# Cross-attention, state-space layer and experts: the kernel's opening put in another order

## The chip, the cores and the metric

The kernel is one launch on the 8 cores of one Trainium2 chip. Each core computes 32 tokens of the output from inputs of its own; no core sends anything to another or waits for one. The metric is the device time of the slowest core, in microseconds. Timed without a profile, the kernel before takes 181.37 us (median of 3 runs, 181.18 to 181.48).

## The reference, cut to what matters

Three layers on x (2 x 128 x 256), each behind a layernorm and added to x:

```
x = x + xattn(layernorm(x), ctx, mask, Wq, Wk, Wv, Wo)     # 16 heads, 8 key/value heads, 2048 context rows
x = x + ssm(layernorm(x), ...)                             # causal conv, state-space scan, gated norm
x = x + experts(layernorm(x), ...)                         # 16 experts, top 2 of the best groups, one shared
```

The first layer takes most of the time, and the change is all in its opening:

```
q = (text @ Wq) per head;  k = (ctx @ Wk), v = (ctx @ Wv) per pair of heads
scores = q k^T / sqrt(128);  masked to -inf;  attn = softmax(scores) over 2048 context rows
out = (attn @ v) per head @ Wo
```

## The kernel before, in words

**Work.** A core holds its batch row's whole context (2048 x 128, also turned: ctxT) and 128 tokens. Keys are never made: a key/value head's Wk is folded into the query, so qk = Wk^T (Wq^T x), and the scores are qk against ctxT itself. The 16 heads are 16 units n, two to a pair i (u = n mod 2). For pair 0 the two weights are multiplied first (`fold_weights`, L409, one call for each head) and then the turned x is projected by the result (`project_q`, L429); for every later pair the query comes first (`project_q(i)`, copied as qT by `take_q`) and is then folded (`fold_k`, L440).

**Precision in two parts.** The large products are made of three: qk and ctxT are each rounded (hi) and their remainder kept (lo), and hi·hi, hi·lo and lo·hi are summed. ScalarE makes the hi parts (`high_ctxT` L854, `high_qk` L850, `high_probs` L808), VectorE the lo parts by a subtraction (`low_copy` L1028, `low_probs` L1046). GpSimd makes both parts of the unturned context (L348, L350) and of the value weights (L329, L331).

**A unit.** `bank_scores(n, j)` (L445) makes scores against one quarter (512 context rows) in PSUM bank j; three products. `mask_bank` (L1032, VectorE) scales a bank, adds the penalty of the mask, writes it to probs and takes its maximum. `exponentials(n)` (L815, ScalarE) runs once all four banks are there. `turn_probs(m, g)` (L460) turns one of the four groups of 128 x 128 blocks of the probabilities into tr_ps, where ScalarE and VectorE take the hi and lo parts. `sums` (L528) multiplies them with the context. The penalty itself is spread over the partitions by TensorE (`spread_mask`, L417, one call for a quarter) and copied by ScalarE (`take_pen`) or, for quarter 1, VectorE.

**Order.** There is no scheduler: each engine runs its own list in the order in which it is written, and waits on semaphores. TensorE's list is L631 to L664 with `even_slot` and `odd_slot` (L543 to L629). At the start it waits for the identity, which GpSimd makes (`const_ok`), and runs `keep_clock` (L523), transposes of the identity whose results nobody reads. Then:

```
keep 14, fold_weights(0), keep 4, turn x (L637), fold_weights(1), project_q(0), spread_mask(0), spread_mask(1)
slot 0: scores (0,0) (1,0) (0,1), mask 2, (0,2), mask 3, (0,3), project_q(1)
slot 1: (1,1), fold_k(1), (1,2), (1,3), turns (0,0) (0,1)
slot 2: (2,0) (2,1), turns (0,2), (2,2), turns (0,3), (2,3), project_q(2), turns (1,0), (3,0), turns (1,1), ...
```

Bank (1,0) goes to a transpose bank (`score_bank`). `turn_probs(m, g)` waits for `turned_lo` of two groups before, since there are two transpose banks. `turn_probs(0, 0)` also waits for exponentials(0), `turn_probs(1, 0)` for exponentials(1).

ScalarE's list (from L860): issue of the load of pair 0's weights, copy of folded weights 0, copy of the turned x, hi of ctxT 0, hi of qk 0, hi of ctxT 1, penalty 0, hi of ctxT 2 and 3, penalties 2 and 3, exponentials(0), hi of qk 1, hi of turned groups (0,0) (0,1), exponentials(1), and on. VectorE's (from L1070): the corner of the identity, the layernorm of x (L1020 to L1026, with a power on GpSimd, L320), the copy of folded weights 1, the mask's bias, lo of ctxT 0, lo of qk 0, lo of ctxT 1, penalty 1, lo of ctxT 2 and 3, the four banks of unit 0, the copy of qT for pair 1 (L1110), banks 0 to 2 of unit 1, lo of qk 1, bank 3. SyncE issues the loads (L275 to L290): x, four quarters of ctxT, the weights of pair 1, the context, the value weights.

## Time and profile before

| | us |
|---|---|
| timed, median of 3 (lowest, highest) | 181.37 (181.18, 181.48) |
| the profiled execution, device time | 182.28 |
| span of its slowest core (core 2) | 180.6 |
| spans of all cores | 178.7 to 180.6 |
| busy on core 2: TensorE, VectorE, ScalarE, GpSimd | 171.5, 117.5, 102.7, 53.5 |

The profile is one execution, seen on each core; the page shows the slowest. A span runs from a core's first to its last instruction. A row of the timeline gives the start, the time from the start of its first instruction to the end of its last, the engine, the line, the operation and how many instructions it merges; the brackets at its end, where there are any, say how long the engine had been idle and what ended that. Ends of matmuls are modelled, so the pace of TensorE is read from one start to the next. "PEclk" is the clock that TensorE was granted, as a share of full speed.

### The profile page before, as it was taken

How to read it: one execution, taken by the hardware profiler on the slowest of the kernel's cores; microseconds unless marked ns; L12 is line 12 of the kernel's file. 1: busy time of each engine (PE TensorE's matmuls, PEld its weight loads, DVE VectorE, ACT ScalarE, POOL GpSimd, SP SyncE). 2: the span in 40 equal slices, each digit the busy share in tenths (PEclk: the TensorE clock that was granted, in tenths of full speed). 3: DMA queues.
4: the chain of work that ended last, by engine and by line, in shares of the span. 5: the costliest groups of instructions: out<-in, count | busy, mean ns of one | idle time of the engine just before them, and what ended most of it. 6: DMA issues, size and time to landing. Idle time of an engine off the chain costs nothing.

```text
span 180.6 us, 3179 instructions; the slowest of 8 cores (178.7 to 180.6 us)
## 1 busy us (share of the span) xinstructions
PE 171.5 (95%) x1178; PEld 146.7 (81%) x1178; DVE 117.5 (65%) x383; ACT 102.7 (57%) x182; POOL 53.5 (30%) x71
## 2 busy tenths in 40 slices
PE   5899999999999999999999999999999999998972
PEld 5777888978888988898898889888889898975540
DVE  0289996588587577948783968487675555843541
ACT  2255856665565847564857485656748620864540
POOL 2105996052006400820090037005501251142000
PEclk9999999999999999999999999999999999999999
DMA  4998999604000220040004000200100990000000
GB/s 114 220 263 233 340 371 292 240 4 145 0 2 0 65 83 0 2 144 5 0 0 147 2 0 2 76 0 0 44 30 4 348 348 2 4 0 0 4 0 7
DMA packets 5523, 15.99 MB, mean 89 GB/s; under 512 B 772, under 2 KB 1796, under 8 KB 5124
## 3 DMA queue, kind: packets, MB, share of 16 engines
q1 hardware_dynamic: 5332, 15.46, 26.9%
q10 hardware_dynamic: 176, 0.33, 0.8%
q8 instruction: 9, 0.15, 0.3%
q14 instruction: 6, 0.05, 0.1%
HBM read 15.76 MB, written 0.03 MB: 87 GB/s over the span
## 4 chain that ended last, share of the span: by engine, by line
PE 88%; DVE 4%; DMA 3%; issue 2%; POOL 1%; POOLq 0%; ACT 0%; DVEq 0%
PE tr_ps L470 16%; PE pv_ps L483 14%; PE sc_ps L454 8%; PE sc_ps L458 8%; PE sc_ps L455 8%; PE pv_ps L489 7%; PE misc_ps L436 4%; DMA wqk_sb<-in_wqk 3%; PE sc_ps L483 2%; PE misc_ps L443 2%; PE sc_ps L693 2%; PE sc_ps L798 2%; PE misc_ps L406 1%; PE misc_ps L405 1%; PE misc_ps L407 1%
## 5 line engine op out<-in xcount | busy, mean ns | idle before, releaser
L812 ACT CAST pt<-tr_ps 128x512 fp32r<-128x512 f32 x64 | 36.7, 588 | 43.6 <-PE tr_ps L470 43.5
L1050 DVE TENSOR_TENSOR pt<-tr_ps,pt 128x512 fp32r<-128x512 f32 x64 | 43.4, 688 | 15.5 <-ACT pt L812 15.4
L1039 DVE CUSTOM_DVE_ANT_0 probs<-sc_ps,pen 128x512 f32<-128x512 f32 x63 | 42.5, 686 | 15.9 <-issue 15.9
L483 PE MATMUL pv_ps<-pt,ctx_hi 128*128 128x512 f32 x112 | 43.8, 417 | 0.0
L470 PE MATMUL tr_ps<-ident,probs 128*128 128x128 f32 x256 | 37.4, 273 | 0.1
L470 PEld LDWEIGHTS tr_ps<-ident,probs 128*128 128x128 f32 x256 | 30.6, 141 | 6.1 <-issue 1.0
L817 ACT ACTIVATE probs<-probs,nmax 128x2048 f32<-128x2048 f32 x16 | 32.2, 2009 | 1.9 <-DVE nmax L1044 1.4
L489 PE MATMUL pv_ps<-pt,ctx_lo 128*128 128x256 f32 x112 | 31.3, 280 | 0.0
L335 POOL TENSOR_TENSOR outT_lo<-outT,outT_hi 128x256 fp32r<-128x256 f32 x7 | 5.1, 732 | 80.0 <-ACT outT_hi L825 80.0
L454 PE MATMUL sc_ps<-ctxT_hi,qk_hi 128*128 128x512 f32 x63 | 28.3, 450 | 0.0
L458 PE MATMUL sc_ps<-ctxT_hi,qk_lo 128*128 128x512 f32 x63 | 24.8, 394 | 0.0
L455 PE MATMUL sc_ps<-ctxT_lo,qk_hi 128*128 128x512 f32 x63 | 24.8, 393 | 0.0
L483 PEld LDWEIGHTS pv_ps<-pt,ctx_hi 128*128 128x128 f32 x112 | 21.1, 188 | 3.8 <-issue 0.3
L489 PEld LDWEIGHTS pv_ps<-pt,ctx_lo 128*128 128x128 f32 x112 | 21.2, 189 | 0.5
L458 PEld LDWEIGHTS sc_ps<-ctxT_hi,qk_lo 128*128 128x128 f32 x63 | 11.8, 188 | 2.8
L454 PEld LDWEIGHTS sc_ps<-ctxT_hi,qk_hi 128*128 128x128 f32 x63 | 11.9, 189 | 1.5
L455 PEld LDWEIGHTS sc_ps<-ctxT_lo,qk_hi 128*128 128x128 f32 x63 | 12.0, 190 | 0.8
L342 POOL TENSOR_TENSOR yacc<-yacc,y_new 128x256 f32<-128x256 f32 x14 | 10.4, 741 | 4.8 <-ACT y_new L841 4.3
L331 POOL TENSOR_TENSOR wvo_lo<-wvo_sb,wvo_hi 128x640 fp32r<-128x640 f32 x7 | 11.0, 1567 | 0.5
L526 PE MATMUL tr_ps<-ident 128*128 128x128 f32 x41 | 7.2, 340 | 1.9 <-POOL ident L314 1.9
L436 PE MATMUL misc_ps<-xnT,wqk_sb 128*128 128x128 f32 x64 | 8.8, 281 | 0.0
L329 POOL TENSOR_TENSOR wvo_hi<-wvo_sb,zero 128x640 fp32r<-128x640 f32 x7 | 8.8, 1258 | 0.0
(225 smaller groups left out, 233.3 us busy)
## 6 DMA issues: line engine op xcount, KB each, us to landing
w_sb<-in_w SPq DMA_DIRECT2D x1, 3072.0 KB, 12.8
w_sb<-in_w SPq DMA_DIRECT2D x1, 2992.0 KB, 19.6
wvo_sb<-in_wvo SPq DMA_DIRECT2D x8, 320.0 KB, 3.0
wqk_sb<-in_wqk SPq DMA_DIRECT2D x7, 320.0 KB, 4.7
win<-in_win_t SPq DMA_DIRECT2D x1, 1288.0 KB, 10.3
ctxT_raw<-in_ctx_t SPq DMA_DIRECT2D x4, 256.0 KB, 6.1
wout<-in_wout_t SPq DMA_DIRECT2D x1, 512.0 KB, 7.6
wqk_sb<-in_wqk ACTq DMA_DIRECT2D x1, 320.0 KB, 4.9
```

Source lines behind the costliest of these rows:

```text
L331: pool.tensor_tensor(wvo_lo[:, i % 2], wvo_sb[:], wvo_hi[:, i % 2].bitcast(F32), ALU.subtract).then_inc(wvo_split, 1)
L436: last = nc.tensor.matmul(misc_ps[:, h * P:(h + 1) * P], wqk_sb[:, p % 2, k * 2 * P + h * P:k * 2 * P + (h + 1) * P], xnT[:, k], start=(k ...
L454: nc.tensor.matmul(score_bank(n, j), qk_hi[:, buf, cols], ctxT_hi[:, js], start=True, stop=False)
L455: nc.tensor.matmul(score_bank(n, j), qk_hi[:, buf, cols], ctxT_lo[:, js], start=False, stop=False)
L458: nc.tensor.matmul(score_bank(n, j), qk_lo[:, buf, cols], ctxT_hi[:, js], start=False, stop=True).then_inc(scores, 1)
L470: last = nc.tensor.transpose(tr_ps[:, g % 2, s * P:(s + 1) * P], probs[:, m % 2, t * P:(t + 1) * P], ident[:])
L483: nc.tensor.matmul(pv_bank(s).rearrange("p (z h t) -> p z h t", z=2, h=2)[:, :, heads], ctx_hi[:, t], pt[s % 2][:, t].rearrange("p (z h t) ...
L489: last = nc.tensor.matmul(pv_bank(s)[:, 0:2 * P], ctx_lo[:, t], pt[s % 2][:, t, 0:2 * P], start=False, stop=(t == ST - 1))
L812: nc.scalar.copy(pt[(m // 2) % 2][:, 4 * g:4 * g + 4, c:c + P], tr_ps[:, g % 2].rearrange("p (s t) -> p s t", s=4)).then_inc(turned_hi, 1)
L817: nc.scalar.activation(probs[:, n % 2], probs[:, n % 2], ACT.Exp, bias=nmax[:, n % 2:n % 2 + 1], scale=1.0, accum_out=zsum[:, n:n + 1]).th ...
L1039: nc.vector.tensor_tensor_reduce(probs[:, n % 2, js], score_bank(n, j), pen[:, js], SCALE, -3e38, ALU.add, ALU.max, mx[:, n % 2, j:j + 1]) ...
L1050: nc.vector.tensor_tensor(buf[:, t4, 2 * P + c:3 * P + c], tr_ps[:, g % 2].rearrange("p (s t) -> p s t", s=4), buf[:, t4, c:c + P].bitcast ...
```

## The change

Seven things change, all ahead of the third pair:

1. The warm-up of TensorE waits for a tile `busy` that VectorE sets, and is 15 f32 products of it (`WARM_START` 15) in place of 14 transposes of the identity and, behind the first fold, 4 more. GpSimd makes the identity straight after its first memset.
2. TensorE turns x right behind the warm-up, then folds both heads' weights, spreads mask quarters 0 and 1, and then projects.
3. The load of pair 0's weights moves from ScalarE's queue to the second place of SyncE's.
4. The first score products of units 0 and 1 are interleaved (`first_scores`) and the other banks of unit 0 go through `early_scores`, which takes the product with ctxT's lo part last.
5. GpSimd makes the lo part of ctxT's last quarter (`ctxT_last`) in place of VectorE.
6. ScalarE copies pair 1's query (`take_q(1)`) and makes the hi part of its fold (`high_qk(1)`), both ahead of exponentials(0); the copy was VectorE's, and the hi part stood behind exponentials(0).
7. Bank (2,0) is scored ahead of the first turns instead of behind them, and VectorE makes the lo part of qk 1 one bank earlier.

```diff
@@ -59,3 +59,3 @@
 
-WARM_START, WARM_FOLD, WARM_OUT, WARM_SSM, WARM_TURN, WARM_Y, WARM_MOE = 14, 4, 6, 17, 5, 2, 13
+WARM_START, WARM_OUT, WARM_SSM, WARM_TURN, WARM_Y, WARM_MOE = 15, 6, 17, 5, 2, 13
 
...
...
@@ -275,2 +277,3 @@
             sp.dma_start(x_sb[:], x).then_inc(x_in, 16)
+            sp.dma_start(wqk_sb[:, 0], wqk[0]).then_inc(wqk_in[0], 16)
             for j in range(NB):
@@ -307,2 +310,5 @@
             pool.memset(ident[:], 1.0).then_inc(const_set, 1)
+            pool.wait_ge(const_set, 1)
+            pool.affine_select(out=ident[:], in_=ident[:], compare_op=ALU.is_equal, fill=0.0, base=0,
+                               pattern=[[-1, P]], channel_multiplier=1).then_inc(const_ok, 1)
             pool.memset(mhalf[:], -0.5).then_inc(const_set, 1)
@@ -313,4 +319,2 @@
             pool.wait_ge(const_set, 7)
-            pool.affine_select(out=ident[:], in_=ident[:], compare_op=ALU.is_equal, fill=0.0, base=0,
-                               pattern=[[-1, P]], channel_multiplier=1).then_inc(const_ok, 1)
 
@@ -322,2 +326,5 @@
             inverse_root(1, slice(0, P))
+            pool.wait_ge(ctxT_high, NB)
+            pool.tensor_tensor(ctxT_lo[:, (NB - 1) * BANK:], ctxT_raw[:, (NB - 1) * BANK:], ctxT_hi[:, (NB - 1) * BANK:].bitcast(F32),
+                               ALU.subtract).then_inc(ctxT_last, 1)
 
@@ -444,2 +451,25 @@
 
+            def first_scores():
+                pe.wait_ge(qkhi_ok, 1)
+                pe.wait_ge(ctxT_high, 1)
+                for n in range(2):
+                    nc.tensor.matmul(score_bank(n, 0), qk_hi[:, 0, n * P:(n + 1) * P], ctxT_hi[:, 0:BANK], start=True, stop=False)
+                pe.wait_ge(qk_ok, 1)
+                for n in range(2):
+                    nc.tensor.matmul(score_bank(n, 0), qk_lo[:, 0, n * P:(n + 1) * P], ctxT_hi[:, 0:BANK], start=False, stop=False)
+                pe.wait_ge(ctxT_low, 1)
+                for n in range(2):
+                    nc.tensor.matmul(score_bank(n, 0), qk_hi[:, 0, n * P:(n + 1) * P], ctxT_lo[:, 0:BANK], start=False, stop=True).then_inc(scores, 1)
+
+            def early_scores(j):
+                js = slice(j * BANK, (j + 1) * BANK)
+                pe.wait_ge(ctxT_high, j + 1)
+                nc.tensor.matmul(sc_ps[:, j], qk_hi[:, 0, 0:P], ctxT_hi[:, js], start=True, stop=False)
+                nc.tensor.matmul(sc_ps[:, j], qk_lo[:, 0, 0:P], ctxT_hi[:, js], start=False, stop=False)
+                if j == NB - 1:
+                    pe.wait_ge(ctxT_last, 1)
+                else:
+                    pe.wait_ge(ctxT_low, j + 1)
+                nc.tensor.matmul(sc_ps[:, j], qk_hi[:, 0, 0:P], ctxT_lo[:, js], start=False, stop=True).then_inc(scores, 1)
+
             def bank_scores(n, j):
@@ -447,5 +477,3 @@
                     pe.wait_ge(qkhi_ok, n // 2 + 1)
-                if n == 0:
-                    pe.wait_ge(ctxT_low, j + 1)
-                if n > 0 and (n, j) != (1, 0):
+                if n > 0:
                     pe.wait_ge(masked, 4 * (n - 1) + j + 1)
@@ -453,7 +481,7 @@
                 buf = n // 2 % 2
-                nc.tensor.matmul(score_bank(n, j), qk_hi[:, buf, cols], ctxT_hi[:, js], start=True, stop=False)
-                nc.tensor.matmul(score_bank(n, j), qk_hi[:, buf, cols], ctxT_lo[:, js], start=False, stop=False)
+                nc.tensor.matmul(sc_ps[:, j], qk_hi[:, buf, cols], ctxT_hi[:, js], start=True, stop=False)
+                nc.tensor.matmul(sc_ps[:, j], qk_hi[:, buf, cols], ctxT_lo[:, js], start=False, stop=False)
                 if j == 0 and n % 2 == 0:
                     pe.wait_ge(qk_ok, n // 2 + 1)
-                nc.tensor.matmul(score_bank(n, j), qk_lo[:, buf, cols], ctxT_hi[:, js], start=False, stop=True).then_inc(scores, 1)
+                nc.tensor.matmul(sc_ps[:, j], qk_lo[:, buf, cols], ctxT_hi[:, js], start=False, stop=True).then_inc(scores, 1)
 
@@ -538,6 +566,2 @@
 
-            def turn_before(n, g):
-                if n > 0:
-                    turn_probs(n - 1, g)
-
             def even_slot(n):
@@ -546,3 +570,2 @@
                 if i == 1:
-                    bank_scores(n, 0)
                     bank_scores(n, 1)
@@ -563,16 +586,19 @@
                     return
-                bank_scores(n, 0)
-                if n == 0:
-                    bank_scores(1, 0)
-                bank_scores(n, 1)
                 if n == 0:
+                    first_scores()
+                    early_scores(1)
                     spread_mask(2)
-                turn_before(n, 0)
-                turn_before(n, 1)
-                bank_scores(n, 2)
-                if n == 0:
+                    early_scores(2)
                     spread_mask(3)
+                    early_scores(3)
+                    project_q(1)
+                    return
+                bank_scores(n, 0)
+                bank_scores(n, 1)
+                turn_probs(n - 1, 0)
+                turn_probs(n - 1, 1)
+                bank_scores(n, 2)
                 bank_scores(n, 3)
                 sums(i - 1, (0,))
-                turn_before(n, 2)
+                turn_probs(n - 1, 2)
                 if i >= 2:
@@ -580,3 +606,3 @@
                 sums(i - 1, (1, 2))
-                turn_before(n, 3)
+                turn_probs(n - 1, 3)
                 sums(i - 1, range(3, 8))
@@ -595,2 +621,3 @@
                     bank_scores(n, 3)
+                    bank_scores(2, 0)
                     turn_probs(0, 0)
@@ -630,6 +657,6 @@
 
+            pe.wait_ge(busy_set, 1)
+            for n in range(WARM_START):
+                nc.tensor.matmul(tr_ps[:, 1, 0:P], busy[:], busy[:], start=True, stop=True)
             pe.wait_ge(const_ok, 1)
-            keep_clock(tr_ps[:, 1], WARM_START)
-            fold_weights(0)
-            keep_clock(tr_ps[:, 1], WARM_FOLD)
             pe.wait_ge(xn_ok, 1)
@@ -638,7 +665,8 @@
             last.then_inc(xnT_ps, 1)
-            fold_weights(1)
-            pe.wait_ge(xnT_ok, 1)
-            project_q(0)
+            for h in range(2):
+                fold_weights(h)
             for j in range(2):
                 spread_mask(j)
+            pe.wait_ge(xnT_ok, 1)
+            project_q(0)
             for n in range(NU):
@@ -859,3 +887,2 @@
 
-            act.dma_start(wqk_sb[:, 0], wqk[0]).then_inc(wqk_in[0], 16)
             act.dma_start(mask_u8[:], mask.rearrange("(c p) -> c p", p=P)).then_inc(mask_in, 16)
@@ -867,6 +894,6 @@
 
-            act.wait_ge(fold_ps, 1)
-            nc.scalar.copy(folded(0), sc_ps[:, 0, 0:KT * P].rearrange("p (k d) -> p k d", k=KT)).then_inc(fold_ok[0], 1)
             act.wait_ge(xnT_ps, 1)
             nc.scalar.copy(xnT[:], tr_ps[:, 0, 0:KT * P].rearrange("p (k t) -> p k t", k=KT)).then_inc(xnT_ok, 1)
+            act.wait_ge(fold_ps, 1)
+            nc.scalar.copy(folded(0), sc_ps[:, 0, 0:KT * P].rearrange("p (k d) -> p k d", k=KT)).then_inc(fold_ok[0], 1)
             high_ctxT(0)
@@ -880,2 +907,4 @@
             take_pen(3)
+            take_q(1)
+            high_qk(1)
 
@@ -914,3 +943,2 @@
                 elif i == 0:
-                    high_qk(1)
                     high_probs(0, 0)
@@ -1069,2 +1097,3 @@
 
+            nc.vector.memset(busy[:], 1.0).then_inc(busy_set, 1)
             dve.wait_ge(const_ok, 1)
@@ -1075,4 +1104,2 @@
 
-            dve.wait_ge(fold_ps, 2)
-            nc.vector.tensor_copy(folded(1), sc_ps[:, 1, 0:KT * P].rearrange("p (k d) -> p k d", k=KT)).then_inc(fold_ok[1], 1)
 
@@ -1080,11 +1107,12 @@
             nc.vector.tensor_scalar(bias16[:], mask_u8[:], -1.0, -MASKED, ALU.add, ALU.mult).then_inc(bias_ok, 1)
+            dve.wait_ge(fold_ps, 2)
+            nc.vector.tensor_copy(folded(1), sc_ps[:, 1, 0:KT * P].rearrange("p (k d) -> p k d", k=KT)).then_inc(fold_ok[1], 1)
 
-            for j in range(NB):
+            dve.wait_ge(pen_ps, 2)
+            nc.vector.tensor_copy(pen[:, BANK:2 * BANK], pen_bank(1)).then_inc(pen_ok[1], 1)
+            low_qk(0)
+            for j in range(NB - 1):
                 js = slice(j * BANK, (j + 1) * BANK)
                 low_copy(ctxT_lo[:, js], ctxT_raw[:, js], ctxT_hi[:, js], ctxT_high, j + 1, ctxT_low)
-                if j == 0:
-                    low_qk(0)
-                if j == 1:
-                    dve.wait_ge(pen_ps, 2)
-                    nc.vector.tensor_copy(pen[:, BANK:2 * BANK], pen_bank(1)).then_inc(pen_ok[1], 1)
+            mask_bank(0, 0)
             for n in range(NU):
@@ -1106,8 +1134,4 @@
                     continue
-                if n == 1:
-
-                    dve.wait_ge(q_ps, 1)
-                    nc.vector.tensor_copy(qT[:], misc_ps[:, 0:2 * P]).then_inc(q_ok, 1)
-                for j in range(NB):
-                    if n == 1 and j == NB - 1:
+                for j in range(1 if n == 0 else 0, NB):
+                    if n == 1 and j == NB // 2:
                         low_qk(1)
```

## Rows read from the trace of the kernel before

**Rows 1.** The page's chain that ended last, shares of the span by engine.

```profile
PE 88%; DVE 4%; DMA 3%; issue 2%; POOL 1%; POOLq 0%; ACT 0%; DVEq 0%
```

**Rows 2.** The cores view: span and mean granted TensorE clock.

```profile
core 0: 178.7 us, clock 1.000
core 2: 180.6 us, clock 0.998
core 3: 179.6 us, clock 0.997
```

**Rows 3.** Timeline of core 3: start, us, engine, line, operation, out<-in, count.

```profile
1.86 3.25 PE L526 MATMUL tr_ps<-ident 128*128 128x128 f32 x14 [1.86 <-POOL ident L314]
5.33 0.41 DVE L1026 TENSOR_SCALAR xn<-x_sb,mv,rstd 128x256 f32<-128x256 f32 x1 [0.68 <-POOL rstd L320]
6.61 0.63 PE L637 MATMUL tr_ps<-ident,xn 128*128 128x128 f32 x2
7.04 1.00 PE L413 MATMUL sc_ps<-wqk_sb 128*128 128x128 f32 x4
9.30 0.37 ACT L852 CAST qk_hi<-misc_ps 128x256 fp32r<-128x256 f32 x1 [1.13 <-PE misc_ps L436]
9.74 0.50 PE L454 MATMUL sc_ps<-ctxT_hi,qk_hi 128*128 128x512 f32 x1
```

**Rows 4.** Timeline of core 0, ahead of its first score.

```profile
6.26 0.38 PE L637 MATMUL tr_ps<-ident,xn 128*128 128x128 f32 x2
6.47 0.61 PE L413 MATMUL sc_ps<-wqk_sb 128*128 128x128 f32 x4
8.24 0.39 PE L425 MATMUL pv_ps<-bias,pick 16*128 16x128 bf16 x4
8.95 0.47 PE L454 MATMUL sc_ps<-ctxT_hi,qk_hi 128*128 128x512 f32 x1
```

**Rows 5.** Timeline of core 2, ahead of its first score.

```profile
6.99 0.41 DVE L1026 TENSOR_SCALAR xn<-x_sb,mv,rstd 128x256 f32<-128x256 f32 x1 [0.68 <-POOL rstd L320]
10.77 0.50 PE L454 MATMUL sc_ps<-ctxT_hi,qk_hi 128*128 128x512 f32 x1
```

**Rows 6.** Windows view, core 3: stretch, length, PE busy, granted clock, DMA share, GB/s.

```profile
1.86:4.90 3.04, 3.04 (x14) 1.00 0.77 204
```

**Rows 7.** Timeline of core 2, GpSimd.

```profile
0.79 0.20 POOL L307 MEMSET ident<- 128x128 f32 x1 [0.29 <-POOLq L1344]
28.37 1.57 POOL L331 TENSOR_TENSOR wvo_lo<-wvo_sb,wvo_hi 128x640 fp32r<-128x640 f32 x1
```

**Rows 8.** Timeline of core 2, TensorE, around the first turns.

```profile
15.40 1.05 PE L436 MATMUL misc_ps<-xnT,wqk_sb 128*128 128x128 f32 x8
17.01 0.70 PE L443 MATMUL misc_ps<-qT,wqk_sb 128*128 128x256 f32 x2
18.93 1.04 PE L470 MATMUL tr_ps<-ident,probs 128*128 128x128 f32 x8
25.49 0.60 PE L470 MATMUL tr_ps<-ident,probs 128*128 128x128 f32 x4
```

**Rows 9.** Timeline of core 2, SyncE: issue of the context quarters.

```profile
1.24 1.83 SPq L278 DMA_DIRECT2D ctxT_raw<-in_ctx_t  x4
```

**Rows 10.** Timeline of core 7, ScalarE: conversion of the last context quarter.

```profile
11.10 0.62 ACT L857 CAST ctxT_hi<-ctxT_raw 128x512 fp32r<-128x512 f32 x1 [1.03 <-DMA ctxT_raw<-in_ctx_t]
```

**Rows 11.** Timeline of core 2, ScalarE: the first two exponentials.

```profile
16.66 2.01 ACT L817 ACTIVATE probs<-probs,nmax 128x2048 f32<-128x2048 f32 x1 [1.39 <-DVE nmax L1044]
20.53 2.02 ACT L817 ACTIVATE probs<-probs,nmax 128x2048 f32<-128x2048 f32 x1
```

**Rows 12.** The page's costliest groups: busy, mean ns of one, idle before and releaser.

```profile
L812 ACT CAST pt<-tr_ps 128x512 fp32r<-128x512 f32 x64 | 36.7, 588 | 43.6 <-PE tr_ps L470 43.5
```

**Rows 13.** Timeline of core 2, VectorE: low parts of unit 0's last two groups.

```profile
23.26 0.69 DVE L1050 TENSOR_TENSOR pt<-tr_ps,pt 128x512 fp32r<-128x512 f32 x1
24.67 0.68 DVE L1050 TENSOR_TENSOR pt<-tr_ps,pt 128x512 fp32r<-128x512 f32 x1
```

More of the change, by code:

```diff
@@ L81, in cross_attention_ssm_moe @@
         x_sb = keep("x_sb", [P, D])
+        busy = keep("busy", [P, P])
         ident = keep("ident", [P, P])
@@ L215, in cross_attention_ssm_moe @@
         win_in, wout_in, w1_in, w2_in, out_sent = sem("win_in"), sem("wout_in"), sem("w1_in"), sem("w2_in"), sem("out_sent")
+        busy_set, ctxT_last = sem("busy_set"), sem("ctxT_last")
         const_set, const_ok, skip_ok, wout_ok = sem("const_set"), sem("const_ok"), sem("skip_ok"), sem("wout_ok")
@@ L563, in even_slot @@
                     return
+                if n == 0:
+                    first_scores()
+                    early_scores(1)
+                    spread_mask(2)
+                    early_scores(2)
+                    spread_mask(3)
+                    early_scores(3)
+                    project_q(1)
+                    return
                 bank_scores(n, 0)
-                if n == 0:
-                    bank_scores(1, 0)
                 bank_scores(n, 1)
-                if n == 0:
-                    spread_mask(2)
-                turn_before(n, 0)
-                turn_before(n, 1)
+                turn_probs(n - 1, 0)
+                turn_probs(n - 1, 1)
                 bank_scores(n, 2)
-                if n == 0:
-                    spread_mask(3)
                 bank_scores(n, 3)
                 sums(i - 1, (0,))
-                turn_before(n, 2)
+                turn_probs(n - 1, 2)
                 if i >= 2:
@@ L638, in _ @@
             last.then_inc(xnT_ps, 1)
-            fold_weights(1)
+            for h in range(2):
+                fold_weights(h)
+            for j in range(2):
+                spread_mask(j)
             pe.wait_ge(xnT_ok, 1)
             project_q(0)
-            for j in range(2):
-                spread_mask(j)
             for n in range(NU):
@@ L866, in take_pen @@
                 nc.scalar.copy(pen[:, j * BANK:(j + 1) * BANK], pen_bank(j)).then_inc(pen_ok[j], 1)
+            act.wait_ge(xnT_ps, 1)
+            nc.scalar.copy(xnT[:], tr_ps[:, 0, 0:KT * P].rearrange("p (k t) -> p k t", k=KT)).then_inc(xnT_ok, 1)
             act.wait_ge(fold_ps, 1)
             nc.scalar.copy(folded(0), sc_ps[:, 0, 0:KT * P].rearrange("p (k d) -> p k d", k=KT)).then_inc(fold_ok[0], 1)
-            act.wait_ge(xnT_ps, 1)
-            nc.scalar.copy(xnT[:], tr_ps[:, 0, 0:KT * P].rearrange("p (k t) -> p k t", k=KT)).then_inc(xnT_ok, 1)
             high_ctxT(0)
```

4 lines of the change are left out of this document (2 added, 2 removed).

## The prediction, made before the changed kernel was seen

> **What bounds the kernel now.** The page first: TensorE has 88% of the chain that ended last [rows 1], so the end moves only with what TensorE does, or with where it stands still. Then the spans of the cores. No core waits for another, and the time is the slowest core's: core 2 in this execution, 180.6 us, where core 3 needs 179.6 [rows 2]. The execution took 182.28 us, so 1.68 lie outside the span. The median of the timed runs, 181.37, less 1.68 is 179.7: in a usual run the slowest core is one like core 3, and core 2's extra microsecond is no part of the median.
>
> The start differs from core to core, the rest does not. Let F be the start of the first score product (L454): 8.95 on core 0, 9.74 on core 3, 10.77 on core 2 [rows 3 to 5]. Span less F is 169.75, 169.86 and 169.83. So a delay ahead of F reaches the end undiminished, and I need two numbers: where F goes, and what is lost behind it.
>
> Ahead of F, core 3 shows the pattern. TensorE starts at 1.86, behind the identity. It does 22 instructions before x: 14 transposes, the four of a fold, 4 transposes. It turns x (L637) at 6.61, 0.216 us for each instruction, though xn has been ready since 5.33 + 0.41 = 5.74 [rows 3]. The windows view gives this stretch a granted clock of 1.00 [rows 6], yet the two turns of x take 0.43 here to the next line's start (6.61 to 7.04) and 0.21 on core 0 (6.26 to 6.47) [rows 3, 4]. By that, core 3 runs at the 1.2 GHz level and core 0, after the same 22 instructions, at 2.4. Core 3 changes over near 7.9: its four fold instructions, at 7.04, are still busy for 1.00 where core 0's are for 0.61 [rows 3, 4]. The step comes 4 to 6 us behind the first instruction.
>
> **The change, ahead of F.** The warm-up waits for a memset on VectorE in place of the identity. GpSimd's memset of this size runs from 0.79 to 0.99 [rows 7]; I take 0.98 for TensorE's start, 0.88 earlier (bounds 0.79 and 1.86). But the warm-up is longer. The 18 keepers were transposes, one instruction each; the 15 new ones are full f32 products, and two of those make the four instructions of a fold (L413 x4) [rows 3]. That is 30 instructions where 22 stood. All slow: 0.98 + 30 x 0.216 = 7.46. With the step at time r, the end is 3.74 + r/2. If r keeps its distance from the first instruction (6.0 us on core 3), it comes at 7.0 and the warm-up ends at 7.2 to 7.3: x is turned 0.7 us later than now, though xn is there at 5.7. On core 2 xn is ready only at 6.99 + 0.41 = 7.40 [rows 5], so there x is turned near 7.5.
>
> From the turn of x to F at the fast level: the turns 0.21; both folds, 8 instructions, 0.86; two mask groups (L425), 0.39 each and overlapping, 0.5, which lay in the shade of the qk_hi copy and now stand ahead of the projection [rows 4]; the projection until its result can be copied, 1.1 (L436: 15.40 + 1.05, and a handover) [rows 8]; from the start of the copy to the first score 0.44 (9.30 to 9.74) [rows 3]. Together 3.1; it was 2.69 on core 0 and 3.13 on core 3, part of that slow. The copies of the folded weights end beside the masks and the first half of the projection; if that cover is gone, one costs up to 0.4. So F becomes 7.3 + 3.1 = 10.4 on a core like 3 (+0.66), and 7.5 + 3.1 = 10.6 on core 2 (-0.17). Bounds on a core like 3: -0.88 (the head start carries through) and +0.9 (slow up to the turn).
>
> **The loads.** wqk moves from ScalarE's queue to second place on SP's, ahead of the four context quarters. An issue there takes 0.46 (L278: four in 1.83) [rows 9]. The first quarters are converted well before F. The last is the one to look at: on core 7 its conversion waited for it until 11.10 [rows 10]. The low part on GpSimd takes an estimated 1.26 us, 512/640 of L331's 1.57 [rows 7], bounds 0.69 (what VectorE needs for such a tile) and 1.57. It is ready at 11.56 + 0.62 + 1.26 = 13.4, and its product stands 4.3 us behind F, at 14.7: free. The bad end, from the same rows: if the 320 KB went ahead of the quarter at 200 GB/s (the windows view's 204 [rows 6]), it is 1.6 us later, 14.6, and the margin is gone. I take 0.46, as the bytes ahead of the quarter are the same and the engines were already shared. The Trainium skill, page "DMA: Bandwidth & Descriptors", section "Issuing engines are not separate DMA queues", says the same of the place: several issuing engines share the same 16 engines and only save issue time. No row of this trace tests it alone.
>
> **Behind F.** TensorE's order stays the same up to the first turns. The interleaved first products need qk_lo 0.4 and the low quarter 1.0 us behind F, when their turn comes. VectorE gives up one subtraction of 0.69 and the qT copy, neither of them waited for on this core, so that brings nothing. What costs is ScalarE's queue. Until now exp(0) ran at 16.66 [rows 11] and qk_hi(1) behind it. Now take_q(1) and high_qk(1) stand ahead of exp(0), and ScalarE works in order: exp(0), and through it the turns, wait for fold_k(1). TensorE comes to that only behind bank (1,1), at 17.01, and its 0.70 end at 17.71 [rows 8]. With the copy behind it, exp(0) starts at 18.0, 1.3 late. It takes 2.01 and the reading of its sum 0.1, so the turns can begin at 20.1. They stood at 18.93 [rows 8]; bank (2,0), pulled ahead of them, fills 0.7 (three products) to 19.63. TensorE stands for 0.5.
>
> It goes on. ScalarE's first two pt copies follow the turns and exp(1) follows the copies, so exp(1) moves by those 1.2 us, from 20.53 to 21.74 [rows 11]. The third copy stands directly behind it and ends 0.59 later [rows 12], so VectorE's low part of the same group moves from 23.26 to 24.36, and the next one, behind a mask and a maximum, from 24.67 to 25.77, done at 26.45 [rows 13]. The second group of unit 1's turns waits for that: it stood at 25.49 [rows 8], would be at 26.0 by the first stall alone, and comes at 26.5, +1.04 in all. Behind that ScalarE waits for TensorE again, as it does for 43.5 us in all [rows 12], so nothing is added and nothing given back. Bounds: 0 (hidden) and 1.33 (the delay of exp(0) whole).
>
> **Sum.** By the profiled execution, core 2: -0.17 + 1.04 = +0.87, 182.28 + 0.87 = 183.15 us. By the usual slowest core: +0.66 + 1.04 = +1.70, 181.37 + 1.70 = 183.07. I say 183.1.
>
> **Rivals.** (B) The clock rises early on every core, as on core 0, 4 us behind the first instruction. Then r = 4.9, x is turned at 6.2, F = 9.3, -0.4; with 1.04 behind it +0.64: 182.0. For it: the warm-up is one stretch of products without a gap. Against it: core 3 was as busy as core 0 and rose 2 us later. (C) Faster: the head start of 0.88 carries through to F, and the detour of exp(0) costs only its first stall: -0.88 + 0.5 = -0.4, 181.0. For it: TensorE does start earlier, and x no longer stands behind a fold and keepers. Against it: 30 instructions for 22. It decides from the point where the detour costs less than the head start. (D) The order does what it says, (2,0) covers all of the exponentials: 0 to 0.4 behind F, and only F is late: +0.66 to +1.1, 182.2. Against it: an in-order ScalarE behind fold_k(1). (E) The last quarter, or GpSimd with it, is late on one of eight cores: 0.5 to 1 more, 183.9.
>
> **Chances.** Forecast 0.58, B 0.18, C 0.09, D 0.10, E 0.05. What a measurement of this kernel can tell from no change is 0.2%: 181.01 to 181.73. Faster 0.08 (most of C), same 0.06 (the edges of C and D), slower 0.86. The forecast's own range is 182.7 to 183.6; taking in B and D and leaving out most of C and E it becomes 181.7 to 183.8.
>
> **What would show it.** Right: the first TensorE instruction near 0.98, 30 of the warm-up until about 7.2, and x turned behind them, not behind xn; F at 10.2 to 10.7 on the slow cores; qk_hi(1) ahead of exp(0) on ScalarE; TensorE waiting some 0.5 us before the first turns and again in unit 1's; span less F near 170.9. Wrong: x turned at 6.2 on all cores (B), span less F still 169.8 (D), a wait for the last low quarter (E), a slowest span under 179.5 (C).

## The result: 1.2% slower

The changed kernel takes 183.72 us (median of 4 runs, 183.39 to 183.77), the kernel before 181.39 (median of 4, 181.18 to 181.48). The ratio is 1.0118, 95% interval 1.0093 to 1.0144: slower by 2.3 us. I had said 183.1, with a range of 181.7 to 183.8. The sign is as predicted, and the loss lies in the two places that were named; the sum was 0.6 too small. It is inside the stated range by 0.1, and just above the forecast's own, 182.7 to 183.6. In the experiments below, medians are over all executions, while ratios leave out the few that ran well above the rest, most of them with a lower granted clock on some cores.

The cores view of the profile after, span and mean granted clock; the execution took 183.39 us, 1.69 outside the span of core 4.

```profile
core 2: 180.7 us, clock 1.000
core 4: 181.7 us, clock 0.997
```

Before, the eight spans lay between 178.7 and 180.6; now all lie between 180.7 and 181.7. No core is untouched, and so part of the loss isn't the slowest core's alone. The page after, the chain by engine and one of the costliest groups, and the same group on the page before:

```profile
PE 88%; DVE 5%; ACT 2%; issue 2%; POOL 1%; POOLq 0%; DVEq 0%
L498 PE MATMUL tr_ps<-ident,probs 128*128 128x128 f32 x256 | 37.5, 273 | 0.7 <-ACT probs L845 0.4
...
L470 PE MATMUL tr_ps<-ident,probs 128*128 128x128 f32 x256 | 37.4, 273 | 0.1
```

The chain is TensorE's as it was [rows 1]. New is a small figure in the second line: ahead of the turns (L498 now, L470 before) TensorE stood idle for 0.7 us in all, 0.4 of it for an exponential, where it was 0.1 before. Such a wait delays everything behind it, so I look at the timeline, first of core 4 up to its first score. Its columns are those of [rows 3].

```profile
1.11 6.21 PE L660 MATMUL tr_ps<-busy 128*128 128x128 f32 x30 [1.11 <-DVE busy L1098]
7.15 0.38 PE L664 MATMUL tr_ps<-ident,xn 128*128 128x128 f32 x2
7.37 1.06 PE L420 MATMUL sc_ps<-wqk_sb 128*128 128x128 f32 x8
8.36 0.39 PE L432 MATMUL pv_ps<-bias,pick 16*128 16x128 bf16 x4
8.90 1.16 PE L443 MATMUL misc_ps<-xnT,wqk_sb 128*128 128x128 f32 x8
10.53 0.50 PE L456 MATMUL sc_ps<-ctxT_hi,qk_hi 128*128 128x512 f32 x1 [0.46 <-ACT qk_hi L880]
```

VectorE on the same core:

```profile
0.89 0.17 DVE L1098 MEMSET busy<- 128x128 f32 x1 [0.89 <-PEq L1368]
4.66 0.41 DVE L1054 TENSOR_SCALAR xn<-x_sb,mv,rstd 128x256 f32<-128x256 f32 x1 [0.76 <-POOL rstd L324]
```

xn is ready at 5.07, and x is turned at 7.15, without a bracket: TensorE was busy with its 30 warm-up instructions the whole time. On each of the eight cores xn is ready between 4.89 and 5.25 and x is turned between 5.92 and 7.15, 1.0 to 2.1 us later. So the load of x bounds no core any more, and the warm-up bounds the turn of x on all of them. F is 9.64 on core 2 and 10.53 on core 4.

Then the same core around the first turns, TensorE:

```profile
18.73 0.40 PE L482 MATMUL sc_ps<-ctxT_hi,qk_hi 128*128 128x512 f32 x1
18.96 0.39 PE L483 MATMUL sc_ps<-ctxT_lo,qk_hi 128*128 128x512 f32 x1
19.19 0.40 PE L486 MATMUL sc_ps<-ctxT_hi,qk_lo 128*128 128x512 f32 x1
19.96 1.09 PE L498 MATMUL tr_ps<-ident,probs 128*128 128x128 f32 x8 [0.38 <-ACT probs L845]
...
22.02 0.66 PE L498 MATMUL tr_ps<-ident,probs 128*128 128x128 f32 x4 [0.26 <-DVE pt L1078]
...
26.49 0.66 PE L498 MATMUL tr_ps<-ident,probs 128*128 128x128 f32 x4
```

and ScalarE:

```profile
16.38 0.37 ACT L876 COPY qT<-misc_ps 128x256 f32<-128x256 f32 x1 [1.20 <-PE misc_ps L443]
17.54 0.37 ACT L880 CAST qk_hi<-misc_ps 128x256 fp32r<-128x256 f32 x1 [0.79 <-PE misc_ps L450]
17.81 2.01 ACT L845 ACTIVATE probs<-probs,nmax 128x2048 f32<-128x2048 f32 x1
```

The first three lines of TensorE are bank (2,0), moved ahead of the turns, and the fourth are the first turns: 0.38 of stall in spite of it. ScalarE waits 0.79 for fold_k(1) with the exponential ready behind it. The exponential starts at F + 7.28, where it stood at F + 5.89 before (16.66 less 10.77) [rows 5, 11]. A second stall of 0.26 follows at turn (0,2), for VectorE's low part. The second group of unit 1's turns is at F + 15.96; it was at F + 14.72 [rows 5, 8]. The +1.24 between them stays to the end: span less F is 171.06 to 171.17 on the eight cores, mean 171.12. Before, it was 169.75 to 169.91 on seven cores, in the mean 169.85, and 170.28 on core 7, whose last context quarter came late [rows 10].

### The profile page after: what moved, and what is told of

It reads as the page before. It is cut to its first block, busy times and chain, and to the rows that moved or that the text cites. A ratio compares the mean times of both kernels' runs of the same rounds, so it can differ in the third digit from the quotient of the medians.

```text
span 181.7 us, 3207 instructions; the slowest of 8 cores (180.7 to 181.7 us)
## 1 busy us (share of the span) xinstructions
PE 172.8 (95%) x1190; PEld 147.5 (81%) x1190; DVE 117.3 (65%) x382; ACT 103.0 (57%) x183; POOL 54.8 (30%) x72
## 4 chain that ended last, share of the span: by engine, by line
PE 88%; DVE 5%; ACT 2%; issue 2%; POOL 1%; POOLq 0%; DVEq 0%
PE tr_ps L498 16%; PE pv_ps L511 14%; PE pv_ps L517 7%; PE sc_ps L486 7%; PE sc_ps L482 7%; PE sc_ps L483 7%; PE misc_ps L443 4%; PE tr_ps L660 3%; PE sc_ps L511 2%; PE misc_ps L450 2%; PE sc_ps L721 2%; PE sc_ps L826 2%; PE misc_ps L412 1%; PE misc_ps L414 1%; PE misc_ps L413 1%
## 5 line engine op out<-in xcount | busy, mean ns | idle before, releaser
L1067 DVE CUSTOM_DVE_ANT_0 probs<-sc_ps,pen 128x512 f32<-128x512 f32 x63 | 42.5, 686 | 15.8 <-issue 15.7
L498 PE MATMUL tr_ps<-ident,probs 128*128 128x128 f32 x256 | 37.5, 273 | 0.7 <-ACT probs L845 0.4
L498 PEld LDWEIGHTS tr_ps<-ident,probs 128*128 128x128 f32 x256 | 30.4, 140 | 7.6 <-DVE pt L1078 1.1
L482 PE MATMUL sc_ps<-ctxT_hi,qk_hi 128*128 128x512 f32 x59 | 26.5, 449 | 0.0
L486 PE MATMUL sc_ps<-ctxT_hi,qk_lo 128*128 128x512 f32 x59 | 23.3, 394 | 0.0
L483 PE MATMUL sc_ps<-ctxT_lo,qk_hi 128*128 128x512 f32 x59 | 23.2, 393 | 0.0
L486 PEld LDWEIGHTS sc_ps<-ctxT_hi,qk_lo 128*128 128x128 f32 x59 | 11.1, 188 | 2.5
L482 PEld LDWEIGHTS sc_ps<-ctxT_hi,qk_hi 128*128 128x128 f32 x59 | 11.1, 189 | 1.2
L483 PEld LDWEIGHTS sc_ps<-ctxT_lo,qk_hi 128*128 128x128 f32 x59 | 11.2, 190 | 0.8
L349 POOL TENSOR_TENSOR yacc<-yacc,y_new 128x256 f32<-128x256 f32 x14 | 10.4, 742 | 4.8 <-ACT y_new L869 4.3
L443 PEld LDWEIGHTS misc_ps<-xnT,wqk_sb 128*128 128x128 f32 x64 | 8.0, 191 | 0.5
```

The source lines that it names most:

```text
L443: last = nc.tensor.matmul(misc_ps[:, h * P:(h + 1) * P], wqk_sb[:, p % 2, k * 2 * P + h * P:k * 2 * P + (h + 1) * P], xnT[:, k], start=(k ...
L482: nc.tensor.matmul(sc_ps[:, j], qk_hi[:, buf, cols], ctxT_hi[:, js], start=True, stop=False)
L483: nc.tensor.matmul(sc_ps[:, j], qk_hi[:, buf, cols], ctxT_lo[:, js], start=False, stop=False)
L486: nc.tensor.matmul(sc_ps[:, j], qk_lo[:, buf, cols], ctxT_hi[:, js], start=False, stop=True).then_inc(scores, 1)
L498: last = nc.tensor.transpose(tr_ps[:, g % 2, s * P:(s + 1) * P], probs[:, m % 2, t * P:(t + 1) * P], ident[:])
L1067: nc.vector.tensor_tensor_reduce(probs[:, n % 2, js], score_bank(n, j), pen[:, js], SCALE, -3e38, ALU.add, ALU.max, mx[:, n % 2, j:j + 1]) ...
```

## The experiments

The theory they test: the loss has two parts that add. One is ScalarE's order with the bank that goes with it, taken for the whole 1.27 us behind F. The other is the warm-up, which makes F late. The rivals: that the loads or GpSimd's part cause it; that the other order behind F (the interleaved first products) costs; that one edit alone would undo it. The time of the kernel before was taken again in each series (181.8 to 182.1 us, wider spread than above), and the ratios are to that.

**1. The order undone, the opening kept.**

```diff
-            bank_scores(2, 0)        # TensorE, ahead of the turns
             turn_probs(0, 0)
...
+            bank_scores(n, 0)        # behind them, as before
-        high_qk(1)                   # ScalarE, ahead of exp(0)
+            high_qk(1)               # behind it, as before
-            if n == 1 and j == NB // 2:
+            if n == 1 and j == NB - 1:
                 low_qk(1)
```

> The changed kernel with the order behind the first score (F) put back: high_qk(1) behind exponentials(0), bank (2,0) behind the first turns, lo of qk 1 one bank later; take_q(1) stays on ScalarE. Theory A (everything lost behind F comes from exponentials(0) standing behind high_qk(1)): exponentials(0) starts at F + 6.1 instead of F + 7.28, the turns at F + 8.2, no wait ahead of them, span less F 169.9 to 170.0 instead of 171.1; time 1.2 us under the changed kernel, 182.5. Theory L (the loss behind F comes from the moved load or from GpSimd's low quarter): span less F stays near 171.

Measured: 182.49 us, ratio 1.0040 (1.0024 to 1.0057). Core 2, TensorE's turns and ScalarE:

```profile
18.37 0.40 PE L486 MATMUL sc_ps<-ctxT_hi,qk_lo 128*128 128x512 f32 x1
18.68 1.09 PE L498 MATMUL tr_ps<-ident,probs 128*128 128x128 f32 x8
...
16.53 2.01 ACT L845 ACTIVATE probs<-probs,nmax 128x2048 f32<-128x2048 f32 x1
18.53 0.36 ACT L880 CAST qk_hi<-misc_ps 128x256 fp32r<-128x256 f32 x1
```

The turns follow the last product without a wait and stand at F + 8.27 (F is 10.41 here), and span less F is 169.99 to 170.14 on seven cores, 170.40 on core 1. The order returns 1.1 of the 1.27. What is left, 0.17, is in the first exponential, at F + 6.12 instead of 5.89. The interleaved products and take_q's new place are both still in this kernel. No run takes the two apart, but the rows give each its share. The maximum for which the exponential waits (nmax), first in the kernel before and then here, with take_q on ScalarE, both on core 2:

```profile
16.47 0.16 DVE L1044 TENSOR_REDUCE nmax<-mx 128x1 f32<-128x4 f32 x1
...
16.25 0.16 DVE L1072 TENSOR_REDUCE nmax<-mx 128x1 f32<-128x4 f32 x1
16.26 0.37 ACT L876 COPY qT<-misc_ps 128x256 f32<-128x256 f32 x1 [1.20 <-PE misc_ps L443]
```

It stands at F + 5.70 before and F + 5.84 here, 0.14 later, and the exponential starts 0.28 behind it instead of 0.19, since the copy stands between them. The 0.14 is the interleaved products': the last score product of unit 0 starts at F + 4.53 here and at F + 4.39 before. The weight load of the first product with ctxT's low part waits for VectorE, on core 4 of the changed kernel as on this one:

```profile
11.58 0.19 PEld L462 LDWEIGHTS sc_ps<-ctxT_lo,qk_hi 128*128 128x128 f32 x1 [0.29 <-DVE ctxT_lo L1058]
```

F is still 9.5 to 10.4, and the ratio still above 1: the other part of the loss is ahead of F.

**2 and 3. Half of that order at a time.** First only high_qk(1) behind exp(0), then only the bank behind the turns.

```diff
-        high_qk(1)
+            high_qk(1)               # 2: this alone
-            bank_scores(2, 0)        # 3: this alone
+            bank_scores(n, 0)
```

> The changed kernel with only high_qk(1) put back behind exponentials(0); bank (2,0) stays ahead of the first turns. Theory A: exponentials(0) at F + 6.1, but bank (2,0) now waits for qk_hi(1) at F + 8.5 and its low part at F + 8.9, so the turns come at F + 9.1 (9.43 in the changed kernel); span less F 170.6 to 170.9. Theory R (the moved bank is the cost, not ScalarE's order): span less F stays 171.1.

> The changed kernel with only bank (2,0) put back behind the first turns; high_qk(1) stays ahead of exponentials(0). Theory A: the turns still come at F + 9.43, TensorE now waits some 1.2 us for them, bank (2,0) is paid behind them but the wait for the first low part (0.26) goes; span less F 171.3 to 171.5. Theory R (the moved bank is the cost): span less F back at 169.9.

Measured: 183.51 us (ratio 1.0100, 1.0075 to 1.0124) and 183.88 us (1.0116, 1.0091 to 1.0141). Both halves disappoint. In 2 the exponential is back at F + 6.12 to 6.17, but the turns are not: they stand at F + 9.35 to 9.40, where I had expected 9.1, and span less F is 170.91 to 171.17, where I had 170.6 to 170.9. Core 2 of experiment 2:

```profile
18.45 0.50 PE L482 MATMUL sc_ps<-ctxT_hi,qk_hi 128*128 128x512 f32 x1 [0.17 <-ACT qk_hi L880]
...
19.26 1.04 PE L498 MATMUL tr_ps<-ident,probs 128*128 128x128 f32 x8
```

Bank (2,0) needs qk_hi(1), which now comes behind the exponential, so the bank itself waits and the turns wait behind the bank. Core 4 of experiment 3:

```profile
17.65 0.40 PE L486 MATMUL sc_ps<-ctxT_hi,qk_lo 128*128 128x512 f32 x1
19.11 1.09 PE L498 MATMUL tr_ps<-ident,probs 128*128 128x128 f32 x8 [1.07 <-ACT probs L845]
```

Here the stall is 1.07 instead of 0.38, and the turns stand at the same F + 9.43; span less F is 171.04 to 171.22, a little under the 171.3 to 171.5 that I had expected. The bank fills 0.7 of a wait that the detour made, and is 0.7 of work that would have been done anyway. The two edits hide each other: with qk(1) early the exponential is late, with the bank early qk(1) must be early, and only both undone bring the time back.

**4. The detour alone, in the kernel before.**

```diff
-                    bank_scores(n, 0)        # n = 2
...
+                    bank_scores(2, 0)
                     turn_probs(0, 0)
...
             take_pen(3)
+            take_q(1)
+            high_qk(1)
...
-                    high_qk(1)
...
-                    nc.vector.tensor_copy(qT[:], misc_ps[:, 0:2 * P]).then_inc(q_ok, 1)
...
-                    if n == 1 and j == NB - 1:
+                    if n == 1 and j == NB // 2:
                         low_qk(1)
```

> The kernel before with only the part behind F: take_q(1) and high_qk(1) on ScalarE ahead of exponentials(0), lo of qk 1 one bank earlier, bank (2,0) ahead of the first turns. If this part alone costs what it seems to, F stays where it was (8.8 to 9.8), exponentials(0) moves from F + 5.9 to F + 7.2, the turns from F + 8.17 to F + 9.35, and span less F from 169.85 to 170.9 or 171.0: 1.1 us on every core, time 1.1 over the kernel before. Rival (the loss needs the new opening too): span less F under 170.4.

Measured: 183.41 us, ratio 1.0074 (1.0041 to 1.0107); span less F 170.94 to 171.18. Core 2:

```profile
19.40 1.10 PE L470 MATMUL tr_ps<-ident,probs 128*128 128x128 f32 x8 [0.41 <-ACT probs L817]
```

The stall is the one of the changed kernel, and so is the second. By itself the detour costs 1.1 to 1.3 on each core, and experiment 1 returned 1.1, so the cost behind F is shown from both sides. The exponential is at F + 7.15 to 7.17 on seven cores, 0.13 ahead of the changed kernel's 7.28: the interleaved products are not in this one.

**5. The warm-up cut to 9 products.** `WARM_START = 9` in place of 15.

> The changed kernel with 9 warm-up products (18 instructions) in place of 15 (30). Theory A: the warm-up ends at 5.0 and x is turned as soon as xn is there, at 5.1 to 5.3 on every core, instead of 5.9 to 7.2; from there folds at the slower pace, or a wait for the weights (on core 1 they came at 6.4), give back part: F 9.3 to 10.2 instead of 9.6 to 10.5 in one execution; span less F unchanged, 171.1; time 0.3 to 0.9 under the changed kernel. Rival: the clock rises that much later that F gains nothing, or is later.

Measured: 182.75 us, ratio 1.0044 (1.0018 to 1.0070), 1.1 less than experiment 3, which has 15 products and, on six of the eight cores, the same span less F. x is turned at 5.11 to 5.83, 0.15 behind xn on all but core 3 (0.20), and F is 8.69 to 9.90. Core 3:

```profile
5.11 0.64 PE L664 MATMUL tr_ps<-ident,xn 128*128 128x128 f32 x2
6.18 1.55 PE L420 MATMUL sc_ps<-wqk_sb 128*128 128x128 f32 x8 [0.44 <-DMA wqk_sb<-in_wqk]
9.83 0.50 PE L456 MATMUL sc_ps<-ctxT_hi,qk_hi 128*128 128x512 f32 x1 [0.46 <-ACT qk_hi L880]
```

The turn comes 2.0 earlier than on core 4 of the changed kernel and the fold only 1.2 earlier: it waits for the weights, and starts at half pace. On the two cores with the earliest F (8.69 and 8.73), span less F rose to 172.41 and 171.77. Core 1, ScalarE:

```profile
10.43 0.62 ACT L885 CAST ctxT_hi<-ctxT_raw 128x512 fp32r<-128x512 f32 x1 [1.79 <-DMA ctxT_raw<-in_ctx_t]
```

A context quarter is late there, as it was on core 7 before [rows 10]. So six products less are worth 1.1 us. What is left over the kernel before, 0.8, is less than the detour's 1.27, so F of the slowest core is now earlier than before. The two late cores show that the loads take over from here.

**6 and 7. The last low quarter back on VectorE; the weights' load back on ScalarE's queue.**

> The changed kernel with the lo part of ctxT's last quarter made by VectorE again, behind its other three. The moved part is worth nothing in either direction: VectorE then reaches unit 0's first bank 0.6 us later, with some 2 us to spare before anything waits for it; exponentials(0) still at F + 7.28, turns at F + 9.43, span less F 171.1. If GpSimd's part mattered (shared port, late quarter), span less F would move by 0.3 or more.

> The changed kernel with pair 0's weights loaded from ScalarE's queue again. Theory A: xn comes later (5.5 to 6.5, as in the kernel before, instead of 4.9 to 5.3), but x is turned behind the warm-up (5.9 to 7.2) all the same, so F stays at 9.6 to 10.6 and the time within 0.3% of the changed kernel. Rival (the new place of the load is what makes the opening late): F falls by 0.5 us or more.

Measured: 183.85 and 183.91 us (the second 1.0124, 1.0071 to 1.0176), both the time of the changed kernel. In 6, span less F is 171.06 to 171.23 on cores 0 to 5 (cores 6 and 7 had a mean granted clock of 0.989). In 7 it is 171.03 to 171.20, but the normalised x is late again. Core 5:

```profile
5.05 0.43 DVE L1048 BATCH_NORM_STATS2 stats<-x_sb 128x6 f32<-128x256 f32 x1 [3.21 <-DMA x_sb<-in_x]
6.64 0.41 DVE L1054 TENSOR_SCALAR xn<-x_sb,mv,rstd 128x256 f32<-128x256 f32 x1 [0.76 <-POOL rstd L323]
```

xn is ready at 5.63 to 7.05 over the cores, against 4.89 to 5.25. In the mean over the cores it is 6.35 against 5.06: the new place of the load brings x forward by 1.3 us, and the long warm-up lets nobody use it.

**8. The masks behind the projection**, the changed kernel otherwise (with VectorE's copy of the second mask behind its first context quarter).

> The changed kernel with only the two mask groups put back behind the first projection. From the turn of x to F it takes 3.37 us now. If the masks are paid in full there, it takes 2.9; if the projection waits for the copies of the folded weights instead (folds end 1.2 behind the turn, the copy on VectorE 0.5 more, then the second half of the projection), 3.0 to 3.1. Span less F 171.1 to 171.3.

Measured: 184.18 us (two runs; 1.0121, 1.0080 to 1.0162). From the turn of x to F it is 2.99 us on each core instead of 3.38. Core 1:

```profile
7.31 1.06 PE L420 MATMUL sc_ps<-wqk_sb 128*128 128x128 f32 x8
8.47 1.13 PE L443 MATMUL misc_ps<-xnT,wqk_sb 128*128 128x128 f32 x8
10.08 0.50 PE L456 MATMUL sc_ps<-ctxT_hi,qk_hi 128*128 128x512 f32 x1
```

The projection starts 1.16 behind the fold instead of 1.53. But the first exponential went to F + 7.53 to 7.56 on cores 0, 2, 3 and 4 and to F + 8.00 to 8.02 on the others, and span less F to 171.29 to 171.44 and to 171.82 and 171.90 (172.4 and 172.5 on cores 7 and 6, whose mean granted clock was 0.989). The first 0.3 fits VectorE's copy of a mask, which now stands behind F, among the low quarters. The rest, on half of the cores, is something that I had not looked for. Core 1, the last two low quarters of VectorE and the one of GpSimd:

```profile
11.58 2.37 DVE L1058 TENSOR_TENSOR ctxT_lo<-ctxT_raw,ctxT_hi 128x512 fp32r<-128x512 f32 x2
12.13 1.27 POOL L328 TENSOR_TENSOR ctxT_lo<-ctxT_raw,ctxT_hi 128x512 fp32r<-128x512 f32 x1 [7.70 <-ACT ctxT_hi L885]
```

VectorE's second subtraction in this row starts just behind GpSimd's and takes 1.77 instead of 0.68. In the changed kernel VectorE's are nearly done when GpSimd's starts, and none is longer. What is taken out ahead of F is paid behind it, or more than paid.

**9 to 12. Is there a version that wins?** Four tries: experiment 1 with 9 products and the masks moved; the kernel before with 9 products on the busy tile and no keepers; the kernel before behind F with the new opening, but the masks behind the projection, and 11 products; the same with 9 products ahead of the turn and 2 behind.

> The changed kernel with three things put right by theory A: the order behind F as in e1_order_back, 9 warm-up products, and the two mask groups behind the projection again. The warm-up is worth 0.5 us or so on the slow cores, as in e4_warm9, the masks another 0.5 of F (10.1 in the changed kernel at the median, here 8.6 to 9.5), span less F 170.0: slowest span 179.5 or less, time 0.1% to 0.4% under the kernel before. Rival (the masks' place cost nothing, as the fold copies are what the projection waits for): F 9.2 to 9.9, time no better than before.

> The kernel before with one idea of the change alone: the warm-up starts on a tile that VectorE sets, as 9 products (18 instructions), and no transposes stand between the first fold and the turn of x. First instruction at 1.11 instead of 1.86, the clock steps up 0.75 earlier, x is turned at 5.9 or when xn is ready instead of 6.6; F 0.3 to 0.8 earlier than before on the slow cores, span less F unchanged at 169.85: time 0.2% to 0.4% under the kernel before. Rival (x is bound by its load, xn up to 6.5): nothing gained on the slowest core.

> The kernel before behind F, with the opening as the runs suggest: 11 warm-up products on VectorE's tile, weights second on SyncE's queue, x turned first (xn is there at 5.0 to 5.4), both folds, projection, masks. x is turned at 5.7 to 5.9, F at 8.7 to 9.6 on every core where before it had 8.8 to 9.8 (10.8 once), span less F 169.8 to 170.2: slowest span 179.3, time 0.1% to 0.4% under the kernel before. Rival (with an earlier F the context quarters are late): span less F up to 170.8 on some cores, and no gain.

> As y1_front11, but 9 products ahead of the turn of x and 2 behind it, so that x is turned at 5.1 to 5.4 and TensorE still does not stand idle until the weights are there (6.1 to 6.5). The same F to within 0.1, as the folds start at the same time; if the copy of the turned x was being waited for, 0.1 earlier. Against e9_masks_w9, where TensorE stood 0.7 us on one core and kept the lower clock until 10, no core should show an F above 9.8.

Measured, in that order: 182.44 (1.0018, 0.9984 to 1.0052), 182.45 (1.0023, 0.9992 to 1.0054), 181.91 (1.0009, 0.9972 to 1.0046) and 182.37 (1.0008, 0.9989 to 1.0027). None differs from the kernel before by anything that can be measured. For the first three I had expected gains of 0.1% to 0.4%, and for the last no F above 9.8; all missed. Most cores are ahead (F 8.36 to 9.19 on seven cores of the first), and a late one or two set the time. Core 5 of the first:

```profile
5.16 0.66 PE L664 MATMUL tr_ps<-ident,xn 128*128 128x128 f32 x2
6.53 2.08 PE L420 MATMUL sc_ps<-wqk_sb 128*128 128x128 f32 x8 [0.71 <-DMA wqk_sb<-in_wqk]
8.40 1.81 PE L443 MATMUL misc_ps<-xnT,wqk_sb 128*128 128x128 f32 x8
10.69 0.50 PE L456 MATMUL sc_ps<-ctxT_hi,qk_hi 128*128 128x512 f32 x1
```

The weights came 0.71 late, and the fold and the projection then took 2.08 and 1.81 where 1.06 and 1.13 are usual: the 1.2 GHz level for most of it. Behind F this core also has a low quarter of 1.77 on VectorE beside GpSimd's, and span less F is 170.81. In the second, x was bound by its load as before (xn ready at up to 7.00), and on core 5 a context quarter was late on top:

```profile
12.30 0.50 PE L456 MATMUL sc_ps<-ctxT_hi,qk_hi 128*128 128x512 f32 x1 [0.96 <-DVE ctxT_lo L1034]
```

In the third the weights came late on core 6, and a context quarter on core 3, where F is 8.91 and span less F 171.19. Core 6:

```profile
6.93 1.16 PE L417 MATMUL sc_ps<-wqk_sb 128*128 128x128 f32 x8 [1.40 <-DMA wqk_sb<-in_wqk]
```

In the last, two cores had F at 11.05 and 11.30, in a profiled execution of 184.35 us, where the median is 182.37. Core 7 kept the slow pace for long (below, on the clock). On core 6 the pace was full and the first context quarter was late:

```profile
11.30 0.47 PE L458 MATMUL sc_ps<-ctxT_hi,qk_hi 128*128 128x512 f32 x1 [1.80 <-DVE ctxT_lo L1038]
```

Everything that arrives ahead of F can become the bound, on some core.

## Why the prediction was right, and where its steps missed

**Start of TensorE.** Predicted 0.98, measured 1.11: I had GpSimd's memset [rows 7] stand for VectorE's, which starts at 0.89.

**The warm-up.** 30 instructions, and x turned behind them and not behind xn: as predicted, and at 7.15 on the slowest core of the profile, where I had 7.2 to 7.3. The rise of the clock is as wide as before: with 0.216 us for an instruction ahead of it and half that behind it, turns at 5.92 to 7.15 put it at 4.2 to 6.7, 3.1 to 5.6 us behind the first instruction. So no core kept the 6.0 that I had carried over from core 3 (core 3 itself has 4.7 now), and that the latest of eight meets my figure for a usual core is in part luck. Cores 1 and 2, with x turned at 5.92 and 6.27, are as early as rival B had them. The others are not, and the time is the latest core's: B fell.

**xn.** I had left it at 5.7 on core 3 and 7.4 on core 2, without a reason, and asked of the load's new place only what it does to the context quarters. It came at 4.9 to 5.25 on all cores; experiment 7 shows that it is the weights' place that does this. This step was wrong, and it cost the forecast nothing for a core like 3, since the warm-up covers it.

**From the turn to F.** Predicted 3.1, measured 3.38 on seven cores (3.73 on core 1, whose fold waited for the weights until 6.40): turns 0.22, both folds 0.99 (I had 0.86), masks 0.54, projection to copy 1.20 (1.1), copy to score 0.43. The folded weights' copies lie beside the masks, as I had it; with the masks gone (experiment 8) they hold the projection for 0.17 (1.16 less 0.99), where my bound was 0.4.

**F of the slowest core.** Predicted +0.66, to 10.4. The usual slowest span in the executions of the changed kernel is 182.0; less 171.12 that is 10.9, against 9.85 before: +1.0. In the seven profiles with this warm-up (the changed kernel and experiments 1, 2, 3, 6, 7 and 8) x is turned at 7.02 to 7.48 on the latest core, and the latest F is 10.4 to 10.8, leaving out experiment 8, which shortens the way to F. Of the 0.5 between 10.4 and 10.9 the stretch from turn to F explains 0.28. The other 0.2 wants x turned at 7.5 in the usual slowest core, which is close to a warm-up that is slow to its end (1.11 + 30 x 0.216 = 7.59). I had taken one core's clock as typical where the time goes by the latest of eight. But the size is not firm, since the 9.85 rests on three executions. In the later series, with 15 and 19 executions, the slowest span of the kernel before is usually 180.1; with span less F taken off on both sides, experiments 1, 2, 3 and 7 then have F later by 0.4, 0.5, 0.6 and 0.8. Whether my 0.66 was too small stays open.

**Behind F.** Predicted +1.04, measured +1.27. Two things were mis-sized. The first is a term that I had put at nothing: the interleaved products wait for the low quarter and cost 0.13 (experiments 1 and 4). The second is turn (0,2). I had the delay reach unit 1's turns through the third pt copy and its low part alone, at F + 15.8, and overlooked this turn, which now waits for VectorE. The brackets understate such waits. From start to start the first turns lose about 0.45 (0.5 predicted, 0.38 in the bracket) and turn (0,2) 0.5 (0.26 in the bracket). It is then 1.07 later than before, and with small losses up to turn (1,1) unit 1's second group came at F + 15.96. The exponential itself was 1.39 late (1.33 predicted), 0.13 of it through the interleaved products.

**The last low quarter.** GpSimd took 1.28 us for it (predicted 1.26), 12.59 to 13.87 on core 4, and its product did not wait. Experiment 6 confirms that in this order it is worth nothing either way, and rival E did not occur. Experiment 8 shows how little was missing: once VectorE's low quarters came a little later beside it, one of the two took 0.5 to 1.1 longer on six of the eight cores.

**The stretch behind F, before.** That it is the same on every core holds for seven of them. Core 7 before had a span less F of 170.28, 0.4 more, for its late context quarter; it was an early core (F 8.82), so the sum was untouched.

The sum is then +1.0 and +1.27, 2.3 us, where I had 0.66 and 1.04; the second term was too small for certain, the first perhaps. Rival D (hidden by the bank) fell by experiments 3 and 4. C fell too: the head start is 0.75, and eight more instructions at 0.216 are 1.7.

## What to carry over

Ask of every instruction that is pulled ahead on an in-order engine what it waits for, and who stands behind it: here a 0.37 us copy held an exponential of 2 us for 1.25 (experiment 4), since its input came late. Work pulled into a wait that the same change makes is no gain; look at both edits together, because undoing one alone returned 0.2 us at most behind F. A warm-up is to end when the data is there, not after; beyond that point shorten it only as far as the next load allows, and count on the slowest of the cores rather than a typical one. Work given to a second engine is free only while it does not run beside its twin on the first.
